# Reordering the transfers of a gated delta-rule and experts kernel, with padded inverse rows and an earlier start of the experts

**Profile.** One profiled execution on the slowest core, in us unless ns is written; L12 is line 12 of the kernel. 1 busy time (PEld: TensorE's weight loads), 2 busy tenths in 40 slices (PEclk: granted clock), 3 DMA queues, 4 the chain that ended last, 5 costly groups with the idle time before them and its releaser, 6 DMA issues.

```text
span 418.0 us, 10713 instructions; the slowest of 8 cores (405.8 to 418.0 us)
## 1 busy us (share of the span) xinstructions
PE 327.3 (78%) x3926; PEld 275.3 (66%) x3926; DVE 230.0 (55%) x676; ACT 226.2 (54%) x750; POOL 142.9 (34%) x178
## 2 busy tenths in 40 slices
PE   7358759579669458978969698888988996898874
PEld 7346548468457346766858587676877886787763
DVE  2779764365597525479937275995634631233321
ACT  2226744354444415786666577675765554556331
POOL 3211736265245405424334344614144101012131
PEclk9555987898896959997989799999889999999998
DMA  6204758385661745234055706145031334000011
GB/s 196 83 1 39 204 99 143 119 172 82 160 143 72 129 113 123 66 90 124 5 81 88 133 18 130 39 98 101 4 93 45 67 52 77 3 16 15 15 37 39
DMA packets 68756, 34.62 MB, mean 83 GB/s; under 512 B 45528, under 2 KB 62560, under 8 KB 68704
## 3 DMA queue, kind: packets, MB, share of 16 engines
q1 hardware_dynamic: 68128, 33.04, 37.2%
q10 hardware_dynamic: 576, 0.89, 0.7%
HBM read 27.29 MB, written 6.63 MB: 81 GB/s over the span
## 4 chain that ended last, share of the span: by engine, by line
PE 38%; DMA 17%; DVE 16%; issue 12%; ACT 7%; SPq 6%; POOL 4%; DVEq 0%; POOLq 0%; ACTq 0%
PE bank L491 5%; PE bank L702 4%; PE bank L729 4%; DMA w_z<-in_W_z 3%; DVE inv_col L1354 3%; DMA moe_comb<-comb_scratch 3%; DVE conv L1232 3%; DVE elim L1352 3%; DMA cum<-cum_rows_scratch 2%; DMA x_tok<-in_x 2%; PE bank L743 2%; PE bank L535 2%; SPq L378 2%; ACT big L1007 2%; PE bank L637 2%
## 5 line engine op out<-in xcount | busy, mean ns | idle before, releaser
L1232 DVE SCALAR_TENSOR_TENSOR conv<-bank,conv_w,conv 128x256 f32<-128x256 f32 (+3 forms) x128 | 82.3, 643 | 29.3 <-ACT conv L946 22.3
L946 ACT ACTIVATE conv<-bank,conv_w 128x512 f32<-128x512 f32 (+1 forms) x48 | 29.5, 615 | 52.9 <-PE bank L491 52.0
L491 PE MATMUL bank<-xh,w_lo 128*128 128x512 f32 (+1 forms) x96 | 45.5, 474 | 4.9 <-DVE conv L1232 4.9
L1619 POOL TENSOR_TENSOR kk<-kk,half 128x4 f32<-128x4 f32 x16 | 17.0, 1065 | 73.5 <-DVE kk L1246 73.5
L743 PE MATMUL bank<-xnT,moe_w 128*128 128x256 f32 x112 | 32.9, 446 | 8.6 <-DMA moe_w<-in_moe_w 8.6
L491 PE MATMUL bank<-xl,w_hi 128*128 128x512 f32 (+1 forms) x96 | 38.4, 400 | 0.0
L491 PE MATMUL bank<-xh,w_hi 128*128 128x512 f32 (+1 forms) x96 | 38.2, 398 | 0.0
L1639 POOL TENSOR_TENSOR rs<-rs,half 128x2 f32<-128x2 f32 x16 | 11.1, 697 | 75.8 <-DVE rs L1329 75.8
L743 PEld LDWEIGHTS bank<-xnT,moe_w 128*128 128x128 f32 x112 | 24.6, 227 | 14.1 <-DMA moe_w<-in_moe_w 9.9
L1573 POOL TENSOR_TENSOR w_lo<-w_raw,w_hi 128x768 fp32r<-128x768 f32 x16 | 29.2, 1824 | 12.8 <-ACT w_hi L935 12.8
L535 PE MATMUL bank<-big 128*128 128x128 f32 (+1 forms) x128 | 28.2, 346 | 5.5 <-DVE big L1270 5.5
(11 more groups left out here) (189 smaller groups left out, 855.4 us busy)
## 6 DMA issues: line engine op xcount, KB each, us to landing
w_raw<-in_W_heads SPq DMA_DIRECT2D x14, 384.0 KB, 5.9
moe_w<-in_moe_w SPq DMA_DIRECT2D x14, 384.0 KB, 6.4
decay<-eg_rows_scratch SPq DMA_DIRECT2D x16, 256.0 KB, 4.9
masked_scratch<-big SPq DMA_DIRECT2D x16, 256.0 KB, 4.4
cum<-cum_rows_scratch SPq DMA_DIRECT2D x16, 128.0 KB, 6.6
w_z<-in_W_z SPq DMA_DIRECT2D x16, 128.0 KB, 3.9
w_out<-in_W_out SPq DMA_DIRECT2D x16, 128.0 KB, 2.6
inv_t<-inv_t_scratch SPq DMA_DIRECT2D x16, 64.0 KB, 2.5
```

Of the source, the lines that this page charges most:

```text
L491: last = nc.tensor.matmul(PJ[m % 2][:, 0:WIN - n0], x[:, a % NSPLIT, col:col + P], y[:, k, n0:WIN], start=(i == 0), stop=(i == len(parts) ...
L946: nc.scalar.activation(ACC[:, ACC_AT[j]:ACC_AT[j] + n], PJ[m % 2][:, skip:skip + n], ACT.Copy, scale=scale).then_inc(S["t0"], 1)
L1232: nc.vector.scalar_tensor_tensor(out=acc, in0=src, scalar=w, in1=acc, op0=ALU.mult, op1=ALU.add).then_inc(S[name], 1)
L1619: nc.gpsimd.tensor_tensor(kk[:, unit(a2)], kk[:, unit(a2)], half[:, 0, :], ALU.pow).then_inc(S["kp"], 1)
```

**Timings so far.**

| | before |
|---|---|
| time, median of 3 | 421.25 us (418.01 to 421.32) |
| profiled execution, its own time | 419.89 us |
| span of its slowest core | 418.0 us (cores 405.8 to 418.0) |
| TensorE busy | 327.3 us, 78% |
| VectorE / ScalarE / GpSimd busy | 230.0 / 226.2 / 142.9 us |
| chain that ended last | PE 38%, DMA 17%, DVE 16%, issue 12%, ACT 7%, SPq 6%, POOL 4% |
| moved by DMA | 34.62 MB in 68756 packets, 45528 of them under 512 B |

**Reference program.**

```python
xn = layernorm(x)                          # x: 4 x 512 tokens x 256, fp32
# branch s: 16 heads of width 128
q, k, v = split(silu(causal_conv4(xn @ W_qkv)))
q = l2norm(q) * 128 ** -0.5;  k = l2norm(k)
beta = sigmoid(xn @ W_b)
g = -exp(A_log) * softplus(xn @ W_a + dt_bias)
for t in tokens:                           # per head, state S 128 x 128
    S = S * exp(g[t])
    delta = (v[t] - k[t] @ S) * beta[t]
    S = S + outer(k[t], delta)
    o[t] = q[t] @ S
o = rmsnorm(o * silu(xn @ W_z)) * norm_weight
s = o @ W_out
# branch g: 8 routed experts of 176 hidden units, top 2, and a shared one of 352
comb = top2 of softmax(xn @ gate_w)
m = sum_e comb[:, e] * (silu(xn @ w_gate[e]) * (xn @ w_up[e])) @ w_down[e]
m = m + (silu(xn @ sw_gate) * (xn @ sw_up)) @ sw_down
out = x + s * silu(m)
```

**Change tried.** The SyncE program of a step is put in another order: the decays are sent for the next head instead of the one after it (and the one pair before the loop instead of two), the blocks of the head of two steps ago are fetched, then the inverses, then expert weights for the tiles that start in the next step, the gate weights, the projection weights, the combine rows; the masked matrices go out last. The decay and the cumulative rows have a semaphore each. The inverses are written as rows padded with zeros to 32, so that each tensor is one contiguous write of 2 KB per partition instead of two writes with 64 B pieces, and the scratch is no longer zeroed at the start; VectorE makes the padding with two multiplications by a parity of the partition for each of the two. The second part of the merge moves from slot 5 to slot 3, before the turn of the values, which then waits for the merge's eviction. Each expert tile starts one step earlier, and the combine weights are made at the end of step 0 instead of in step 1. The odd chunks of x are issued from ScalarE's queue before its weights, the even ones from SyncE's. `ident32` and `second` are made in step 3. Some tiles share memory with others.

```diff
-COMB_STEP = 1
+COMB_STEP = 0
+ONES_STEP = 3
...
     for m in range(NHT):
-        t = 2 + m // 2
+        t = 1 + m // 2
...
-NRAW, NSPLIT, NMOE, NCBB, NOG, NT64, NTD, NWZ, NE_, AHEAD = 3, 2, 4, 3, 4, 3, 3, 4, 3, 1
+NRAW, NSPLIT, NMOE, NCBB, NOG, NT64, NTD, NWZ, NE_, AHEAD = 3, 2, 4, 4, 4, 3, 3, 4, 3, 1
...
+    def tiles_up(t):
+
+        return sorted(m for (u, s), m in TICK_AT["up"].items() if u == t)
...
                 sp.dma_start(CUM[:, a % NE_], D["cum_rows"].rearrange("r t -> (r t)")
-                             [a * WIN + PRE * P:(a + 1) * WIN].partition_broadcast(P)).then_inc(S["eb"][a % NE_], 16)
+                             [a * WIN + PRE * P:(a + 1) * WIN].partition_broadcast(P)).then_inc(S["qc"][a % NE_], 16)
...
-                for name, x in (("inv_t", XT), ("inv", XI)):
-                    for v in range(2):
-                        sp.dma_start(bass.AP(tensor=D[name].tensor, offset=(g % 2) * GH * NCH * P * BL + v * SB * (BL + 1),
-                                             ap=[[BL * BL, P // 2], [BL, SB], [1, SB]]), x[v:P:2]).then_inc(S["xd"], 16)
+                for name, x in (("inv_t", XPT), ("inv", XPI)):
+                    sp.dma_start(D[name][g % 2].rearrange("h c (q j) i -> (h c q) (j i)", j=SB),
+                                 x[:].rearrange("p j i -> p (j i)")).then_inc(S["xd"], 16)
...
-            for c in range(NCH):
+            for c in range(0, NCH, 2):
                 sp.dma_start(X[:, c, :], D["x"][P * c:P * c + P, :]).then_inc(S["x"][c], 16)
...
-            sp.wait_ge(S["zt"], 1)
-            for name in ("inv_t", "inv"):
-                sp.dma_start(D[name].rearrange("b h c p i -> (b h c p i)").rearrange("(p n) -> p n", p=P),
-                             BIG[:, RING - 1, 0:2 * GH * NCH * BL]).then_inc(S["zd"], 16)
...
             decays(0)
-            decays(1)
             back = 0
             for t in range(STEPS):
...
-                if t < NMOE:
-                    load_experts(t)
-                if live(A_AT_STEP.get(t + 2)):
-                    decays(A_AT_STEP[t + 2])
-                if t == COMB_STEP:
-                    sp.wait_ge(S["cc"], 1)
-                    sp.dma_start(D["comb"], combT[:]).then_inc(S["cd"], 16)
-                    comb_rows(0)
-                    comb_rows(1)
+                if live(a0):
+                    decays(a0)
+                if live(A_AT_STEP.get(t - 2)):
+                    blocks_in(A_AT_STEP[t - 2])
+                while back in M_STEP and M_STEP[back] <= t + AHEAD and back // GH in [ELIM_DONE[d] for d in ELIM_DONE if d[0] < t]:
+                    blocks_back(back)
+                    back += 1
+                for m in tiles_up(t + 1):
+                    if m % 2 == 0:
+                        load_experts(m)
                 for gate in gates_at(t + 1):
...
+                if live(a0) and a0 + NRAW - 1 < NH:
+                    load(a0 + NRAW - 1)
+                for m in tiles_up(t + 1):
+                    if m % 2:
+                        load_experts(m)
+                if t == COMB_STEP:
+                    sp.wait_ge(S["cc"], 1)
+                    sp.dma_start(D["comb"], combT[:]).then_inc(S["cd"], 16)
+                for m in tiles_up(t + 1):
+                    if m < NEXP_T:
+                        comb_rows(m)
                 if live(yq):
...
-                while back in M_STEP and M_STEP[back] <= t + AHEAD and back // GH in [ELIM_DONE[d] for d in ELIM_DONE if d[0] < t]:
+                for d in ELIM_DONE:
+                    if d[0] == t:
+                        blocks_out(ELIM_DONE[d])
+                if live(a2):
+                    masked_out(a2)
+                if t in [d[0] for d in ELIM_DONE]:
                     blocks_back(back)
                     back += 1
-                if live(a2) and a2 % GH:
-                    blocks_in(a2 - 1)
-                for s in range(SLOTS):
-                    if s == 3 and live(a2):
-                        masked_out(a2)
-                        if a2 % GH == GH - 1:
-                            blocks_in(a2)
-                    m, done = TICK_AT["up"].get((t, s)), TICK_AT["down"].get((t, s))
-                    if live(m) and m + 2 < NEXP_T:
-                        comb_rows(m + 2)
-                    if live(done) and done + NMOE < NHT:
-                        load_experts(done + NMOE)
-                    if (t, s) in ELIM_DONE:
-                        blocks_out(ELIM_DONE[t, s])
-                        blocks_back(back)
-                        back += 1
-                if live(a0) and a0 + NRAW - 1 < NH:
-                    load(a0 + NRAW - 1)
...
             def turn_v(a, mg):
...
                 if live(mg):
-                    pe.wait_ge(S["mr"], mg + 1)
+                    pe.wait_ge(S["me"], 6 * mg + 6)
...
                     level(up, 1, None)
-                if live(a2):
-                    turn_v(a2, mg)
+                if live(mg):
+                    merge(mg, 1)
                 tick(t, 3)
...
                     grams(a2, (3,))
+                if live(a2):
+                    turn_v(a2, mg)
...
-                if live(mg):
-                    merge(mg, 1, a2, None)
                 if live(a0):
                     project(a0, KEY)
...
+            for c in range(1, NCH, 2):
+                act.dma_start(X[:, c, :], D["x"][P * c:P * c + P, :]).then_inc(S["x"][c], 16)
             for a in range(2):
                 act.dma_start(WR[:, a, :], D["W_heads"][a]).then_inc(S["raw"][a], 16)
...
                 if j1 == SB - 1:
-                    nc.vector.tensor_copy(XI[:], XT[:].rearrange("p j i -> p i j")).then_inc(S["xr"], 1)
+                    if g:
+                        dve.wait_ge(S["xd"], 32 * g)
+                    turned = XT[:].rearrange("p j i -> p i j")
+                    for x, src in ((XPT, XT[:]), (XPI, turned)):
+                        for v in range(2):
+                            last = nc.vector.tensor_scalar(x[:, :, SB * v:SB * v + SB], src, parity[:, v:v + 1], None, ALU.mult)
+                    last.then_inc(S["xr"], 1)
```

More of the change, by code:

```diff
@@ L193, in program @@
     WZ = sb("w_z", [P, NWZ, KT, P]); WO = sb("w_out", [P, 2, DM]); CW = sb("conv_w", [P, NH, 3 * NTAP])
-    ident = sb("ident", [P, P]); ident4 = sb("ident4", [P, WIN]); ident32 = sb("ident32", [P, NCH, BL]); nw = sb("norm_w", [P, 1])
+    ident4 = sb("ident4", [P, WIN]); ident = ident4[:, 0:P]; ident32 = sb("ident32", [P, NCH, BL]); nw = sb("norm_w", [P, 1])
     E = sb("decay", [P, NE_, WIN]); CUM = sb("cum", [P, NE_, OWN])
     ACC = sb("conv", [P, 2 * WIN + OWN]); TAP3 = sb("tap3", [P, WIN]); VT = sb("v_col", [P, WIN]); JK = sb("junk", [P, 2, P])
-    NB = sb("blocks", [P, 2, SB, SB]); XT = sb("inv_col", [P, SB, SB]); XI = sb("inv_row", [P, SB, SB])
+    NB = sb("blocks", [P, 2, SB, SB]); XT = sb("inv_col", [P, SB, SB]); XPT = sb("inv_col_pad", [P, SB, BL]); XPI = sb("inv_row_pad", [P, SB, BL])
     TMP = sb("elim", [P, 64]); TU = sb("inv16_t", [P, NTD, NCH, BL]); TD = sb("inv16", [P, NTD, NCH, BL])
-    R32 = sb("rest32", [P, NCH, BL]); second = sb("second", [P, 1]); ones64 = sb("ones64", [NH * NCH, P]); D64 = sb("diag64", [NH * NCH, NH * NCH])
+    R32 = sb("rest32", [P, NCH, BL]); second = sb("second", [P, 1]); parity = sb("parity", [P, 2]);
     T64 = sb("inv64", [P, NT64, NCH, 64])
@@ L206, in program @@
     XO, GT = X[:, 0:OCH, :], X[:, OCH:NCH, :]
+    combT, zer, ones64, D64 = OG[0:NE, 2], OG[0:NH * NCH, 3, 0:P], OG[0:NH * NCH, 3, P:2 * P], DP[0:NH * NCH, 0, 0:NH * NCH]
     SG, H, CBB = YT, OG, sb("moe_comb", [P, NCBB, OWN])
@@ L217, in program @@
     W2 = sb("w2", [P, NCH, NH]); PL = sb("pl", [P, NCH, NH]); EG = sb("eg", [P, NH, NCH])
-    ER = sb("er", [NH * NCH, P]); GR = sb("gr", [NH * NCH, P]); zer = sb("zer", [NH * NCH, P])
+    ER = sb("er", [NH * NCH, P]); GR = sb("gr", [NH * NCH, P]);
     L = sb("lg", [P, OCH, NE]); M = sb("mx", [P, OCH]); SUM = sb("sm", [P, OCH]); SC = sb("sc", [P, OCH, NE])
     EQ = sb("eqm", [P, OCH, NE]); SEL1 = sb("sel1", [P, OCH, NE]); REV = sb("rev", [P, NE])
-    CB = sb("cb", [P, OCH, NE]); combT = sb("combT", [NE, OWN])
+    CB = sb("cb", [P, OCH, NE])
     PS = [ctx.enter_context(nc.psum_tensor(f"bank{i}", [P, 512], FP32)) for i in range(8)]
@@ L248, in program @@
         "mu", "sg", "hp", "mh", "md", "my")}
-    for n, k in (("x", NCH), ("raw", NRAW), ("moe", NMOE), ("eb", NE_), ("wz", NWZ), ("wo", 2), ("td", NTD), ("ni", 2), ("cbb", NCBB)):
+    for n, k in (("x", NCH), ("raw", NRAW), ("moe", NMOE), ("eb", NE_), ("qc", NE_), ("wz", NWZ), ("wo", 2), ("td", NTD), ("ni", 2), ("cbb", NCBB)):
         S[n] = [ctx.enter_context(nc.semaphore(f"x_{n}{i}")) for i in range(k)]
@@ L375, in blocks_out @@
                         sp.wait_ge(S["td"][i], 32 * len(range(i, GH * (g - 1), NTD)))
-                for name, x in (("inv_t", XT), ("inv", XI)):
-                    for v in range(2):
```

(78 more changed lines are left out.)

**Effect.** Change in run time: -6.8%.

The changed kernel takes 392.24 us (median of 4 runs, 391.4 to 398.65) against 421.28 us (also 4 runs) for the one before; the ratio is 0.9317, with a 95% interval of 0.9251 to 0.9382. The profiled execution took 391.4 us, and its slowest core spans 389.5 us. In both profiled executions one die took 1.1 to 1.3% longer than the other at a lower clock; over executions without that, the mean granted clock of the eight cores is 0.903 to 0.906 for the kernel before and 0.925 for the changed one.

What follows compares the result with a forecast made beforehand. In the first half TensorE was taken to lack data, with one SyncE queue waiting for POOL. Gains of 29 us less about 4 us of losses gave 421 - 25 = 396 us, 8 times in 10 between 383 and 409.

Steps and rivals of the forecast that it cites:

- a queue that stands: First half: one SyncE queue issues nearly every transfer, stands 112.0 us for POOL's query scaling, with ready weights behind it.
- the first decay: Start: the first decay shows 9.0 us behind a second head's pair; with 1 MB of zeroing gone, 4 us less.
- The inverse, counted at 8 and 2 us: At 136 to 151 us small-row transfers hold TensorE 10.3 us; contiguous rows issued first save 8, a second such wait 2.
- x on two queues: Start: the chain shows 8.2 us until x is in; two queues, ahead of the weights, save 4 us.
- Experts a step earlier: From 34 to 136 us, 22.5 us idle, 8.6 of expert waits for weights; earlier experts fill part, 8 us less.
- The merge, counted at 4 us of loss: Second merge waits for the first's result, value turn behind its eviction; with two more VectorE operations, about 4 us more.
- The way to slower that the prediction feared most: Merge in adjacent slots: TensorE waits for VectorE and ScalarE, 3 us in ten steps, 30 us; ending near 426 us.
- late combine rows: A weaker loss, given no size: combine rows, sent after more transfers, arrive late for the experts that now come earlier.
- the steps to 136 us: The term for 34 to 136 us, where 22.5 us are idle: 8 us less.
- from head 8 to head 15: Two terms: 2 us from the second wait for the inverse, 3 of 13.9 us idle from 151 to 237 us.
- The last 122 us: End of the kernel: the prediction said the last 180 us, near full clock and busy, change little.

**Why the prediction was right, and which of its terms were not.**

The forecast was 396 us (383 to 409), about 25 us less, faster with a chance of 0.93. The measured 392.24 us lies in the range, 29 us less, ratio 0.9317 (0.9251 to 0.9382). The mechanism, a queue that stands, was right. That the sum came so near was in part luck, as its terms missed in both directions. A "head" below is the start of that head's query projection, by which the work can be followed.

**The main cause.** In the kernel before, SyncE asked at the head of each step for the decays of the head after next. Their buffer was held until POOL had scaled the query of an earlier head, in the middle of that very step, so the one queue stood 112.0 us in all, with the write of the inverse, gate weights and others behind it. With only the decays sent one step later, by three lines of the kernel before, it took 387.02 us, a ratio of 0.9269 (0.9146 to 0.9392) to its own run of the kernel before, and the changed kernel's whole gain is there. With the whole new order but the decays early again, the ratio was 1.0985. The prediction named this wait as what held the transfers back; that step held, though the sum gave it no term of its own and spread the gain over terms for x, the first decay, the experts and the small rows. The Trainium skill's page "DMA: Bandwidth & Descriptors", in its section "Anatomy of one DMA — SWDGE (gpsimd) path", says that any semaphore wait happens on the issuing sequencer before dispatch, and that the DMA engines do not wait. For SyncE's queue the trace agrees: an inverse that was ready at 128.7 us left at 138.55 us, and for the first 5.4 us of that the queue stood for POOL.

**The inverse, counted at 8 and 2 us.** The step from head 7 to head 8 fell from 27.6 to 13.0 us, the wait for the inverse from 13.2 to 1.1 us. The size was near, 12.1 us of wait against 10. The reason given was partly wrong: the prediction said that the small-row writes and reads held TensorE, and counted on contiguous rows, issued first. The place in the queue was what mattered. Padded rows alone changed nothing (ratio 0.9975, 0.9918 to 1.0032), since their write still left 9.2 us after its data; the later decays alone, with the narrow pieces kept, left one wait of 2.6 us. What the wide rows add once they are issued in time is not settled: with narrow pieces and zeroing put back in the changed kernel the ratio was 0.9496 (0.9396 to 0.9595), but two other kernels with narrow pieces reached 0.9352 and 0.9269. The same page of the Trainium skill, under why small descriptors are slow, gives each packet a fixed overhead. No run here isolates it: packets under 512 B fell from 45528 to 28984 in the changed kernel, yet the kernel that kept all 45528, with the later decays, is as fast.

**x on two queues and the first decay, counted at 4 us each.** The statistics of the last chunk of x start at 6.12 us in place of 10.34, 4.2 us earlier, and the first query projection at 25.4 in place of 30.5 us. The term for x was right where it was looked for, but it did not reach the end: in the changed kernel with the experts put back to step 2, head 1 starts at 35.2 us (before 40.2), and head 2 at 52.0 us (before 51.9), after a wait of 3.6 us for expert weights in a stretch where the DMA engines are busy for 0.93 of the time. The lead turned into a wait for transfers. The kernel with only the later decays also sends just one pair before the loop, with x on one queue and the zeroing kept, and its head 2 starts at 52.2 us: nothing gained by then. x on two queues was not tried alone, nor was leaving out the zeroing.

**Experts a step earlier, counted in 8 us for the early steps.** This step failed. From head 0 to head 2 the changed kernel takes 33.1 us in place of 21.4, 11.7 us more. Part of that is the experts' own work, 24 more matmuls; 6.6 us is a wait of TensorE for the first expert weights, issued among decays and projection weights. With the experts put back to step 2 the ratio was 0.9313 (0.9211 to 0.9415), the same within about a point. Nor do the traces show the early tiles paying back in later steps: against that kernel the changed one is 6.5 us behind at head 2, 5.6 us at head 8 and 4.0 us at head 15, on another and slower chip. The gain of the steps from 2 to 7 (86.4 to 75.8 us) comes from the queue: with the later decays alone they take 71.2 us (52.2 to 123.4).

**What the prediction did not see: a new wait.** In the changed kernel the masked matrix goes out last in its step, and its blocks are fetched at the head of the next one. Before the first elimination that write took 9.7 us to land, among transfers that kept the DMA engines busy for 0.97 of the time; VectorE waited 7.0 us for the blocks and TensorE 8.3 us for VectorE. All four kernels with the new order and late decays have this wait (5.6 to 8.3 us), and the kernel before with only the later decays has none. The place of that write was not tried alone, so that it is the cause is read from the traces. So the rest of the new order was not needed for the gain, and it has a price; as ratios, 0.9317 and 0.9352 against 0.9269, the difference lies within the intervals.

**The merge, counted at 4 us of loss.** No such loss is seen. TensorE waited 11.7 us in 8 waits for the merge's eviction ahead of the query's turn before, and waits 11.3 us in 10, at most 2.0 us each, ahead of the values' turn after. It changed its place. The way to slower that the prediction feared most, 3 us in each of ten merge steps, did not come, and neither did late combine rows: GpSimd, which waited 6.1 us for them before, does not wait for them in the changed kernel. The merge was not tried alone.

**What the sum left out.** The clock. TensorE's busy time for the same 3926 matmuls fell by 7.4 us, and the granted clock of the step from head 7 to head 8 rose from 0.81, a mix of the 1.2 and the 2.4 GHz level, to 1.00, all at 2.4 GHz; the kernel with the later decays alone shows 1.00 there as well. The rows show what came before a low clock: in the 7.4 us of work after the 10.3 us wait for the inverse it was 0.65, and 1.00 in the next 8 us; in the changed kernel it was 0.64 in the 7.5 us after the 8.3 us wait. So 21.1 us of less waiting and 7.4 us of clock make the 28.5 us between the spans.

**Where luck came in.** Up to head 7 the forecast had 16 us of gain (x, first decay, the steps to 136 us), and the traces show 4.0 us (134.3 in place of 138.3). It was made up by 14.6 us in the next step, where 8 were forecast, by 9.2 us from head 8 to head 15, where 5 were, and by a loss of 4 us that did not come. The last 122 us changed by 0.7 us, as the prediction said they would hardly change.

**What to carry to other kernels.**

Where one queue issues nearly all transfers, look for the wait at which it stands, and ask what stands behind it and not how long it is: after the change the queue waits about as long as before, 270 against 279 us, but mostly with nothing urgent behind. Where something urgent did stand behind, the fetch of the first blocks, TensorE lost 8.3 us. Ask for a buffer only once its last reader lies in a past step; here, loading one step further ahead than that was not prefetching but a block. A transfer that was quicker to issue brought nothing while it left 9 us late, and an earlier start of work brought nothing while TensorE then waited 6.6 us for its weights. When a change with many parts is fast, try its parts alone: here one of them carried the gain, and another had added a wait.

**What had not been expected of the hardware.**

The place of one pair of transfers decided more than all the rest. Sent a step later in the old order, with one pair less before the loop, it took the kernel to 0.927 of its time; sent early in the new order, to 1.099, where the same new order with the pair sent late stood at 0.935. TensorE did the same 3926 matmuls in each. Waits for data cost more than their own length: in the slowest of these kernels TensorE was busy for 340.5 us with those matmuls and in the quickest for 314.8 us, at a mean granted clock of 0.846 and 0.926 on the profiled core. So of the 75.5 us between their spans (457.8 and 382.3 us) 25.7 us is clock and 49.8 us idle time.
